# Half of a convolution's taps and two norms' statistics moved from VectorE to ScalarE and GpSimd, with a new timetable

## What was changed

Blocks 1 and 3 of the convolution (SUMMED_BY_POOL) get their three further taps as products by ScalarE, from the PSUM bank into the four tiles of scratch, and GpSimd adds them to xs. Blocks 0 and 2 stay on VectorE. For the first norm and for the last one, ScalarE makes the sums with accumulating outputs, by a pass of Identity and one of Square; the first norm uses hT as a place for the unused output, the last one prodT, and its sums come with the copy out of PSUM. GpSimd's short chain for the reciprocal root takes scaled sums in place of mean and variance. Nearly all tasks get new beats. Scratch and hT are used in more tasks, with the waits that this needs.

```diff
+SUMMED_BY_POOL = (1, 3)
...
-    ("F", "st", "dve"): (7,),
-    ("F", "ag", "dve"): (8,),
-    ("F", "rs", "pool"): (18,),
-    ("F", "cvA", "dve"): (35, 37, 38, 42),
-    ("F", "cvB", "dve"): (37, 37, 39, 42),
-    ("F", "cvC", "dve"): (37, 37, 40, 44),
-    ("F", "res", "pe"): (36, 38, 41, 66),
-    ("F", "res", "act"): (38, 45, 47, 70),
+    ("F", "sum", "act"): (0,),
+    ("F", "sq", "act"): (11,),
+    ("F", "rs", "pool"): (19,),
+    ("F", "cvA", "dve"): (35, None, 38, None),
+    ("F", "cvB", "dve"): (36, None, 39, None),
+    ("F", "cvC", "dve"): (36, None, 39, None),
+    ("F", "tap", "act"): (None, 36, None, 43),
+    ("F", "cv", "pool"): (None, 45, None, 48),
+    ("F", "res", "pe"): (33, 40, 44, 61),
+    ("F", "res", "act"): (34, 46, 47, 67),
...
-    ("B", "rb", "pool"): (300,),
-    ("B", "x1", "pool"): (304,),
-    ("B", "rb1", "pool"): (317,),
+    ("B", "rb", "pool"): (301,),
+    ("B", "x1", "pool"): (305,),
+    ("B", "rb1", "pool"): (310,),
-    ("L", "st", "dve"): (455,),
-    ("L", "ag", "dve"): (460,),
-    ("L", "rs", "pool"): (473,),
+    ("L", "sq", "act"): (448,),
+    ("L", "rs", "pool"): (451,),
...
-            def rstd(steps, batch, mv, ve, rs, nm, names):
-
-                pool.tensor_scalar(ve[:, :], mv[:, :, 1], EPS, None, ALU.add).then_inc(steps.step(names[0]), 1)
+            def rstd(steps, batch, mean, var, unit, factor, ve, rs, nm, names):
+
+                pool.tensor_scalar(ve[:, :], var, unit, EPS, ALU.mult, ALU.add).then_inc(steps.step(names[0]), 1)
                 pool.wait_ge(steps.sem, steps.done(batch, names[0]))
                 pool.tensor_tensor(rs[:, :], ve[:, :], minus_half[:, :], ALU.pow).then_inc(steps.step(names[1]), 1)
                 if nm is not None:
-                    pool.tensor_tensor(nm[:, :], mv[:, :, 0], minus_one[:, :], ALU.mult).then_inc(steps.step(names[2]), 1)
+                    pool.tensor_tensor(nm[:, :], mean, factor[:, :], ALU.mult).then_inc(steps.step(names[2]), 1)
...
-                pool.wait_ge(f_dve.sem, f_dve.done(b, "ag3"))
+                pool.wait_ge(f_act.sem, f_act.done(b, "sq3"))
...
+            def conv_task(b, c, use):
+                pool.wait_ge(f_act.sem, f_act.done(b, f"cv{c}"))
+                for back in range(1, TAPS):
+                    tile = (3 * SUMMED_BY_POOL.index(c) + back - 1) % 4
+                    pool.wait_ge(f_act.sem, f_act.done(b, f"tp{c}{back}"))
+                    if back > 1:
+                        pool.wait_ge(f_pool.sem, f_pool.done(b, f"cv{c}{back - 1}"))
+                    pool.tensor_tensor(xs[b.parity][:, c, back:], xs[b.parity][:, c, back:], scratch[:, tile, 0:T - back],
+                                       ALU.add).then_inc(f_pool.step(f"cv{c}{back}"), 1)
...
+            def front_sum(b, k, use):
+                act.wait_ge(xf_in, b.count(16, 16))
+                if b.turn is not None or b.const > 0:
+                    act.wait_ge(B_out, b.count(16, 0))
+                for j in range(TB):
+                    act.activation(hT[:, j // 2, j % 2 * D:(j % 2 + 1) * D], x_front[:, j, :], ACT.Identity,
+                                   accum_out=sum_f[:, j:j + 1]).then_inc(f_act.step(f"sm{j}"), 1)
+
+            def front_square(b, k, use):
+                act.wait_ge(f_act.sem, f_act.done(b, "sm3"))
+                for j in range(TB):
+                    act.activation(hT[:, j // 2, j % 2 * D:(j % 2 + 1) * D], x_front[:, j, :], ACT.Square, scale=-1.0 * D, bias=sum_f[:, j:j + 1],
+                                   accum_out=var_f[:, j:j + 1]).then_inc(f_act.step(f"sq{j}"), 1)
+
+            def out_square(b, k, use):
+                act.wait_ge(l_act.sem, l_act.done(b, "out3"))
+                for j in range(TB):
+                    act.activation(flat(prodT[:, 2 * j:2 * j + 2, :]), o_rows[:, j, :], ACT.Square, scale=-1.0 * D, bias=sum_o[:, j:j + 1],
+                                   accum_out=var_o[:, j:j + 1]).then_inc(l_act.step(f"sq{j}"), 1)
...
+            def tap_task(b, c, use):
+                act.wait_ge(f_pe.sem, f_pe.done(b, f"xs{c}"))
+                for back in range(1, TAPS):
+                    product = 3 * SUMMED_BY_POOL.index(c) + back - 1
+                    if product >= 4:
+                        act.wait_ge(f_pool.sem, f_pool.done(b, f"cv{SUMMED_BY_POOL[(product - 4) // 3]}{(product - 4) % 3 + 1}"))
+                    elif product == 0 and b.shift(-1).exists:
+                        act.wait_ge(f_dve.sem, f_dve.done(b.shift(-1), "d13"))
+                        if b.shift(-3).exists:
+                            act.wait_ge(b_pe.sem, b_pe.done(b.shift(-3), "lg"))
+                    act.activation(scratch[:, product % 4, 0:T - back], use.bank[:, 0:T - back], ACT.Copy,
+                                   scale=conv_w_sb[:, c, TAPS - 1 - back:TAPS - back]).then_inc(f_act.step(f"tp{c}{back}"), 1)
...
-                act.wait_ge(f_dve.sem, f_dve.done(b, "cvC3"))
+                act.wait_ge(f_dve.sem, f_dve.done(b, "cvC2"))
+                act.wait_ge(f_pool.sem, f_pool.done(b, "cv33"))
...
-                act.activation(o_rows[:, j, :], use.bank[:, 0:D], ACT.Copy).then_inc(l_act.step(f"out{j}"), 1)
+                act.activation(o_rows[:, j, :], use.bank[:, 0:D], ACT.Identity, accum_out=sum_o[:, j:j + 1]).then_inc(l_act.step(f"out{j}"), 1)
...
-            def front_stats(b, k, use):
-                dve.wait_ge(xf_in, b.count(16, 16))
-                stats(f_dve, x_front, st_f, "st")
-
-            def front_aggregate(b, k, use):
-                aggregate(f_dve, b, st_f, mv_f, "st", "ag")
...
-            def out_stats(b, k, use):
-                dve.wait_ge(l_act.sem, l_act.done(b, "out3"))
-                stats(l_dve, o_rows, st_o, "st")
-
-            def out_aggregate(b, k, use):
-                aggregate(l_dve, b, st_o, mv_o, "st", "ag")
```

More of the change, by code:

```diff
@@ L102 @@
-    ("F", "res", "act"): (38, 45, 47, 70),
-    ("F", "silu", "act"): (71,),
[L104 to L114, removed]
@@ L128 @@
-    ("B", "ag1", "dve"): (304,),
-    ("B", "rb1", "pool"): (317,),
[L130 to L135, removed]
+    ("B", "keep", "pool"): (255,),
+    ("F", "sum", "act"): (0,),
+    ("F", "sq", "act"): (11,),
+    ("F", "rs", "pool"): (19,),
+    ("F", "h", "act"): (16,),
+    ("F", "hT", "pe"): (18, 25),
@@ new lines @@
+    ("F", "hT", "act"): (22, 29),
+    ("F", "x", "sp"): (93,),
+    ("F", "xs", "pe"): (32, 34, 36, 38),
+    ("F", "xs", "act"): (34, 36, 38, 43),
+    ("F", "cvA", "dve"): (35, None, 38, None),
[5 more added lines that the diff above has]
+    ("F", "res", "act"): (34, 46, 47, 67),
+    ("F", "silu", "act"): (71,),
@@ new lines @@
+    ("F", "proj", "pe"): (72,),
+    ("F", "proj", "act"): (76,),
+    ("F", "B", "sp"): (63,),
+    ("F", "Ct", "pe"): (93,),
+    ("F", "Ct", "act"): (103,),
+    ("F", "dt", "pe"): (82, 83, 100, 107),
+    ("F", "dt", "act"): (89, 89, 106, 112),
+    ("F", "ex", "act"): (91, 97, 109, 119),
+    ("F", "ln", "act"): (93, 97, 111, 120),
+    ("F", "w", "pool"): (101, 103, 117, 126),
+    ("F", "w2", "pool"): (101, 109, 125, 126),
+    ("F", "d1", "dve"): (96, 105, 120, 123),
+    ("F", "row", "sp"): (96, 127, 136),
@@ new lines @@
+    ("B", "y", "pe"): (265, 265, 265, 265),
+    ("B", "u", "dve"): (264, 264, 264, 269),
+    ("B", "o", "pool"): (274, 276, 277, 279),
+    ("B", "wo", "pe"): (279, 281, 282, 287),
+    ("B", "r", "dve"): (283, 287, 287, 288),
+    ("B", "st", "dve"): (293,),
+    ("B", "ag", "dve"): (294,),
+    ("B", "rb", "pool"): (301,),
+    ("B", "t", "act"): (299,),
+    ("B", "x1", "pool"): (305,),
+    ("B", "st1", "dve"): (304,),
+    ("B", "ag1", "dve"): (305,),
+    ("B", "rb1", "pool"): (310,),
+    ("B", "xn", "act"): (313,),
@@ L136 @@
+    ("B", "xnT", "pe"): (314, 316),
+    ("B", "xnT", "act"): (318, 319),
+    ("B", "cum", "dve"): (322, 322),
+    ("B", "rt", "pe"): (322, 324, 327, 331),
+    ("B", "rt", "act"): (328, 328, 330, 335),
     ("B", "gelu", "act"): (337,),
     ("B", "logit", "pe"): (341,),
-    ("B", "logit", "act"): (344,),
-    ("B", "logit_rows", "pe"): (345,),
+    ("B", "logit", "act"): (342,),
+    ("B", "logit_rows", "pe"): (347,),
     ("B", "lb", "dve"): (345,),
-    ("B", "mx", "dve"): (346,),
-    ("B", "sub", "pool"): (354,),
@@ L143 @@
-    ("B", "ex", "act"): (347,),
+    ("B", "mx", "dve"): (345,),
+    ("B", "sub", "pool"): (355,),
+    ("B", "ex", "act"): (348,),
     ("B", "sm", "dve"): (347,),
[L145 to L151, removed]
-    ("L", "cum", "act"): (357, 360, 368, 379, 391, 392, 408, 432),
[4 rows of a table removed]
@@ L157 @@
-    ("L", "out", "act"): (382, 401, 440, 445),
-    ("L", "st", "dve"): (455,),
-    ("L", "ag", "dve"): (460,),
-    ("L", "rs", "pool"): (473,),
-    ("L", "t", "act"): (469,),
+    ("B", "sn", "pool"): (357,),
+    ("B", "rc", "dve"): (348,),
+    ("B", "wa", "pool"): (357,),
+    ("B", "gT", "pe"): (368,),
+    ("B", "gT", "act"): (374,),
+    ("L", "cum", "pe"): (348, 350, 362, 374, 387, 390, 402, 428),
```

(60 more changed lines are left out.)

30 lines of the change are left out of this document (6 added, 24 removed), and 8 rows, old and new, of the table TIMETABLE.

## The program it belongs to

```python
def attn(x, norm_scale, w_in, conv_w, conv_b, A_log, D, w_xproj, w_dt, b_dt, w_out):
    h = x * rsqrt(mean(x * x) + EPS) * norm_scale
    xs, res = split(h @ w_in, 2)                       # 512 channels each
    res = silu(res)
    xs = silu(causal_depthwise_conv(xs, conv_w, conv_b))   # 4 taps
    delta, B, C = split(xs @ w_xproj, [16, 32])
    delta = softplus(delta @ w_dt + b_dt)
    deltaA = exp(delta[..., None] * -exp(A_log))       # 16 states
    deltaBx = (delta * xs)[..., None] * B[:, :, None, :]
    ys = scan over time: s = deltaA * s + deltaBx
    y = einsum('blcn,bln->blc', ys, C)
    return x + ((y + xs * D) * res) @ w_out

x = x + layernorm(attn(layernorm(x)))
x = x + layernorm(ffn(layernorm(x)))    # 2 branches of 8 gated experts with a cumulative sum
```

## The kernel as it stood

| | before |
|---|---|
| median of 3 runs | 2573.84 us (2567.31 to 2573.85) |
| profiled execution, its own time | 2574.76 us |
| its span in the trace | 2572.9 us |
| VectorE (DVE) busy | 2291.9 us, 89% |
| TensorE (PE) busy | 2179.5 us, 85% |
| GpSimd (POOL) busy | 1752.1 us, 68% |
| ScalarE (ACT) busy | 1704.3 us, 66% |
| granted TensorE clock, mean | 0.936 of full speed |

### One profiled run, no edit

The page is one execution under the profiler, slowest core; times in us unless marked ns, Lnnn a source line. Parts: engine busy times, 40 slices in busy tenths (PEclk is TensorE's granted clock), DMA queues, the critical chain, the costliest instruction groups (busy, mean ns, idle before and its releaser), DMA issues.

```text
span 2572.9 us, 35477 instructions
## 1 busy us (share of the span) xinstructions
PE 2179.5 (85%) x9268; PEld 1305.7 (51%) x9268; DVE 2291.9 (89%) x3172; ACT 1704.3 (66%) x3353; POOL 1752.1 (68%) x1227
## 2 busy tenths in 40 slices
PE   5666788888898988888898888989888888888788
PEld 2434455454554645455464545546454555546454
DVE  1599999999999999999899999999999999999941
ACT  3555585958668594876758586685948767595643
POOL 0759586767858676695867768586766958677611
PEclk9776899999999999999899999999999999999999
DMA  5011010101002011110101011020101001011100
GB/s 123 28 46 30 20 58 25 58 26 54 31 20 64 25 56 29 54 30 26 59 25 55 29 54 31 19 64 25 57 28 54 30 26 58 25 50 32 35 1 17
DMA packets 83383, 101.58 MB, mean 39 GB/s; under 512 B 23480, under 2 KB 49872, under 8 KB 83168
## 3 DMA queue, kind: packets, MB, share of 16 engines
q1 hardware_dynamic: 83168, 99.06, 13.1%
HBM read 90.13 MB, written 8.91 MB: 38 GB/s over the span
## 4 chain that ended last, share of the span: by engine, by line
DVE 33%; issue 28%; POOL 15%; PE 15%; ACT 4%; DVEq 1%; POOLq 0%; ACTq 0%
DVE h L1259 15%; POOL bx L714 9%; DVE yT L1275 9%; PE bank L744 8%; PE stateT L913 3%; DVE xs L1163 3%; DVE prod L1234 2%; PE bank L888 2%; POOL x_back L646 1%; POOL scratch L630 1%; POOL scratch L636 1%; DVE xs L1175 1%; ACT decay L1119 1%; DVE rows L1187 1%; ACT cum_sb L1084 1%
## 5 line engine op out<-in xcount | busy, mean ns | idle before, releaser
L714 POOL TENSOR_TENSOR bx<-dx,B_rows 128x1024 f32<-128x1024 f32 x512 | 1206.6, 2363 | 379.3 <-DVE h L1259 374.7
L1259 DVE TENSOR_TENSOR_SCAN h<-decay,bx 128x512 f32<-128x512 f32 x1024 | 1237.7, 1209 | 57.4 <-ACT decay L1119 50.9
L1119 ACT ACTIVATE decay<-delta,decay_rate 128x512 f32<-128x512 f32 x1024 | 706.6, 692 | 487.3 <-DVE h L1259 477.3
L913 PE MATMUL stateT<-ident,h 128*128 128x128 f32 x4096 | 668.8, 295 | 264.9 <-DVE h L1259 179.5
L913 PEld LDWEIGHTS stateT<-ident,h 128*128 128x128 f32 x4096 | 498.8, 149 | 614.5 <-issue 333.2
L1275 DVE SCALAR_TENSOR_TENSOR yT<-stateT,C_tok,yT 128x512 f32<-128x512 f32 x960 | 697.8, 727 | 34.3 <-PE stateT L913 29.7
L744 PE MATMUL bank<-hT,w_in_sb 128*128 128x512 f32 x512 | 247.5, 621 | 34.7 <-DVE xs L1163 33.7
L744 PE MATMUL bank<-k_to_expert,cumT 128*128 128x512 f32 x512 | 266.4, 647 | 4.1 <-DVE prod L1234 4.1
L744 PE MATMUL bank<-q_to_expert,xnT 128*128 128x512 f32 x512 | 248.0, 608 | 1.9 <-ACT C_tok L1007 1.9
L1084 ACT ACTIVATE cum_sb<-bank,gate 128x64 f32<-128x64 f32 x1024 | 222.7, 328 | 35.6 <-PE bank L744 33.3
L888 PE MATMUL bank<-expert_to_out,prodT 128*128 128x256 f32 x1024 | 241.8, 379 | 0.0
(11 more groups left out here) (162 smaller groups left out, 2412.9 us busy)
## 6 DMA issues: line engine op xcount, KB each, us to landing
B_rows<-B_scratch SPq DMA_DIRECT2D x256, 256.0 KB, 3.2
x_front<-in_L_attn_x SPq DMA_DIRECT2D x16, 512.0 KB, 4.6
x_back<-in_L_attn_x SPq DMA_DIRECT2D x16, 512.0 KB, 4.1
out<-x_back SPq DMA_DIRECT2D x16, 512.0 KB, 3.3
w_in_sb<-in_L_attn_w_in SPq DMA_DIRECT2D x1, 1024.0 KB, 5.9
h<-in_L_ffn_V_fwd SPq DMA_DIRECT2D x2, 256.0 KB
h<-in_L_ffn_W_inv_exp SPq DMA_DIRECT2D x2, 256.0 KB
h<-in_L_ffn_W_fwd SPq DMA_DIRECT2D x2, 256.0 KB
```

What stands on the lines that cost most here:

```text
L714: pool.tensor_tensor(bx[use % BX_RING][:, :, :], dx[q.parity][:, 2 * half:2 * half + 2, :], row, ALU.mult).then_inc(s_bx.step(f"{n},{half} ...
L913: last = pe.transpose(stateT[j % 2][:, c * P:(c + 1) * P], h[n % 2][:, c, j * P:(j + 1) * P], ident[:, :])
L1119: act.activation(decay[c % 2][:, :], delta[q.parity][:, c, :], ACT.Exp, scale=decay_rate[:, c, n:n + 1]).then_inc(s_exp.step(f"{n},{c}"), 1)
L1259: dve.tensor_tensor_scan(h[n % 2][:, c, :], decay[c % 2][:, :], bx[(2 * n + c // 2) % BX_RING][:, c % 2, :], 0.0, ALU.mult, ALU.add).then_ ...
```

## Measured

The edit saved 2.8% of the run time.

The changed kernel takes 2501.75 us in the median of 4 runs (2494.88 to 2508.51), against 2573.85 us for the kernel before beside it. The ratio is 0.9717 with a 95% interval of 0.9678 to 0.9755: 2.8% faster. The four runs lie in two pairs: 2508.51 and 2507.70 us at a mean granted TensorE clock of 0.929, 2495.80 and 2494.88 us at 0.940 and 0.938.

The account below looks back on a forecast made before the run. VectorE was taken to bound the steady state. From 2573.8 us, 115 us of work taken off and 25 us of new waits added gave 2484 us, with a range of 2448 to 2530 us.

Parts of the forecast that it names:

- VectorE's stream set the period: Steady state: VectorE bounds it, busy 140.8 of 145 us, against TensorE 128.0, GpSimd 107.7 and ScalarE 103.7.
- The work taken off: VectorE's stream: half the tap additions and two norms' statistics leave, 124 us of rows, counted as 115 us of wall time.
- The new waits: Scan's feeds from ScalarE and GpSimd, and TensorE's shorter period: 20 to 30 us charged in all.
- GpSimd's burst of additions: Beats 45 and 48: additions run past the ring of three bx halves, stalling the scan 8 us or more a batch.
- TensorE's small reserve: TensorE keeps its 128 us in a shorter period, with only some 10 us to spare.
- The other side: GpSimd's burst and late decays: over 160 us of waits against 115 us saved, near 2620 us; chance of slower 0.07.
- late decays: Scan's input from ScalarE: its longer queue delays decays by 2 us more a batch, in the slower case.

## Looking back

### Why the prediction was right, and where its sum was off

**The main cause.** The kernel got 72 us faster because 97.4 us of busy time left VectorE's stream between the first and last scan, and only 24.8 us of new idle time came back. The prediction had VectorE's stream set the period: it is busy for 2250.9 of 2357.2 us before and 2153.5 of 2284.6 us after. That step was right. The runs show it directly: at the new beats, taking the work off VectorE and putting it nowhere brought the time from 2655.1 to 2484.9 us. The changed kernel, which does the work on ScalarE and GpSimd, took 2501.75 us, so the moved work costs only about 17 us where it now stands.

**The cause is a pair.** The prediction gave the new beats no term of their own. The runs show that neither half of the change brings anything without the other. With the work moved and the old beats kept, VectorE's busy time fell by 95.0 us and its idle time grew by 104.6 us, and the kernel took 2591.1 us, slower than 2574.1 us. With the new beats and the old work it took 2655.1 us. Moving the work costs 17 us at the old beats and gains 153 us at the new ones. That the forecast came out near the measured time is owed in part to new beats that fit the moved work, which it had not examined. Two places of this were shown. With the moved work at the old beats VectorE waited 42.7 us for a residual sum that GpSimd reached late; moving VectorE's statistics two beats and the aggregates one beat later took the time to 2574.8 us. At the new beats with the old work TensorE waited 81.6 us for VectorE to leave the PSUM banks of the convolution, against 33.4 us before; putting the convolution's and the projection's beats back took the time from 2655.1 to 2603.1 us. The other beats, which hold the rest of the difference, weren't taken apart. The Trainium skill, Perfetto Trace Analysis, "Optimizing Scalar/DVE Operations", says that work may be worth moving to ScalarE or even GpSimd when VectorE is saturated. The trace agrees that it pays, and the runs add the condition: it won 72 us with fitting beats and lost 17 us without them.

**The work taken off: the step that missed.** The prediction summed 124 us from the rows and counted 115 us of wall time. VectorE's busy time fell by 106.6 us over the whole span (2291.9 to 2185.3 us) and by 97.4 us in the scan stretch. Two things were missed. Instructions overlap their neighbours by more than the 9 us allowed for: the busy times of VectorE's groups, shapes apart, add up to 2493.6 us before and 2370.3 us after, 123.3 us less, and 16.7 us of that had lain under other instructions. And 9.2 us lay in the prologue and the tail, outside the stretch whose length the scans make.

**The new waits: right in size, off in place.** Predicted were 20 to 30 us, measured 24.8 us. The size is partly luck: it is what remains of three waits that grew by 42.3 us and of one, 14.1 us for GpSimd's scratch, that went away unforeseen. GpSimd's burst of additions was feared to starve the scan of bx, but waits for bx grew only from 5.8 to 12.8 us. Waits for decays grew from 50.9 to 69.4 us, but hardly by ScalarE's added work: without that work they were still 66.1 us, and 49.8 us at the same beats with all of the old work on VectorE. They came with the lighter VectorE. Transposed states, which the prediction named only in passing as TensorE's small reserve, took 16.8 us more. TensorE keeps its 2013 us of work in a stretch of 2285 us instead of 2357 us, and its part of the chain that ended last rose from 15% to 31%, which fits that, though no run here shortened TensorE's work to show it.

**What was not in the sum.** The first scan comes 5.9 us later. With the added work left out it came 9.6 us earlier than in the changed kernel, so the new passes lengthen the way to it. But the old work at the new beats also began its scans 4.8 us later than before, and the moved work at the old beats 2.8 us later in one kernel and 0.6 us earlier in another that is the same up to there. So the 5.9 us can't be put down to the moved work alone.

**The sum again.** 97.4 less 24.8, less 5.9, less 0.5 us in the tail gives 66.2 us on the profiled spans; the medians differ by 72.1 us, as the profiled run was the slowest of its four. Predicted were 90 us, 2484 us; the 2501.75 us lie within the range of 2448 to 2530 us. On the profiled spans the 24 us between 90 and 66.2 us are 17.6 us of work that VectorE didn't lose in the stretch, 5.9 us of the later first scan and 0.5 us of the tail.

**The other side.** The way to a slower kernel was priced at 2620 us, by a GpSimd so late that the scan stalls and by late decays. With the moved work at the old beats something of the kind did happen: 42.7 us at the residual sum and not at bx, and decays at 85.3 us, in a kernel of 2591.1 us.

### What to carry to other kernels

In a software pipeline of in-order engines, moved work and its place in the other streams are one change: price the work by the busy time of the bounding engine in the steady stretch, not by the sum of rows, and then ask for each consumer whether it stands behind the engine that got busier. When an expected gain fails to appear after a move, look at the bounding engine's waits before giving the move up: with the moved work at the old beats they had grown by 105 us, more than the 95 us of work saved. A bank or buffer that an engine frees later is paid by whoever fills it next, so look at the filler's waits too.

### What the runs showed of the hardware

An accumulating output on ScalarE is not free: each such pass has a second instruction behind it that reads the accumulator. ScalarE's groups with shapes apart, of the changed kernel:

```profile
L980 ACT ACTIVATE hT<-x_front,sum_f 128x256 f32<-128x256 f32 x64 | 32.1, 537 | 0.0
...
L1156 ACT ACTIVATE o_rows<-bank 128x256 f32<-128x256 f32 x64 | 23.4, 367 | 18.3 <-PE bank L908 18.3
...
L980 ACT ACTIVATION_READ_ACCUMULATOR hT<-x_front,sum_f 128x1 f32 x64 | 14.6, 228 | 0.0
L1156 ACT ACTIVATION_READ_ACCUMULATOR o_rows<-bank 128x1 f32 x64 | 12.4, 193 | 0.0
```

The four kinds of pass over 256 columns take 0.37 to 0.54 us, and each read of the accumulator 0.19 to 0.23 us, 16 of them a batch. The copy out of PSUM isn't slower itself: as Identity with a sum it took 0.367 us, as Copy without one in the kernel before 0.382 us.

GpSimd's additions for the convolution took 1.27 us for the first of each three (511 columns) and 1.09 us for the second and third (510 and 509 columns), which follow on the same tile; why is not shown.

A VectorE addition with both inputs in SBUF disturbs GpSimd. GpSimd's group concerned, and then the timeline of GpSimd and of VectorE in the changed kernel (start, duration):

```profile
L644 POOL TENSOR_TENSOR scratch<-scratch 128x512 f32<-128x512 f32 x64 | 88.1, 1377 | 41.1 <-ACT scratch L1092 41.0
```

```profile
1353.25 1.27 POOL L644 TENSOR_TENSOR scratch<-scratch 128x512 f32<-128x512 f32 x1
1354.60 1.28 POOL L650 TENSOR_TENSOR scratch<-scratch,dx 128x512 f32<-128x512 f32 x1
...
1356.68 1.73 POOL L644 TENSOR_TENSOR scratch<-scratch 128x512 f32<-128x512 f32 x1 [0.18 <-ACT scratch L1092]
```

```profile
1356.62 0.67 DVE L1218 TENSOR_TENSOR delta<-delta,scratch 128x512 f32<-128x512 f32 x1
```

The third GpSimd instruction has the form and size of the first, and took 1.73 us instead of 1.27 us with VectorE's delta addition, begun just before, beside it. It is no single case: of the 64 instructions of this line 15 began while a delta addition was under way and took 1.49 to 1.74 us, and the other 49 took at most 1.29 us. The Trainium skill, SBUF — State Buffer, "SBUF: two separate sides", states that a VectorE instruction with two SBUF inputs and a GpSimd instruction that reads SBUF exclude each other on a shared port pair; these rows agree. In the kernel before only one of the 64 met an addition so, and their mean was 1283 ns; it is 1377 ns in the changed kernel and 1376 ns with the old work at the new beats. So the new beats cost GpSimd 6 us here, and the moved work nothing.
